# Heads' probabilities in a graph network: hi and lo blocks in one buffer, one transposing transfer of 4096 columns

## The chip, the cores and the metric

The kernel runs on one core of one Trainium2 chip. The metric is the device time of one execution in microseconds (us). The kernel before takes 1240.56 us, the median of three runs (1239.69 to 1240.86).

## What is computed

128 graphs of 128 nodes, each node with 256 features, pass four layers, each added to its input behind a layer norm and a ReLU: a graph attention (L0), a sum over neighbours (L1), an attention of eight heads (L2), and a second graph attention (L3). The change lies in L2:

```python
    def _L2_gnn_ref(h, adj, Wq, bq, Wk, bk, Wv, bv, Wo, bo):
        ...
        q = split_heads(h @ Wq.T + bq)
        k = split_heads(h @ Wk.T + bk)
        v = split_heads(h @ Wv.T + bv)
        scale = 1.0 / np.sqrt(D_HEAD)
        scores = jnp.einsum('bhqd,bhkd->bhqk', q, k) * scale
        mask = (adj == 0)[None, None, :, :]
        scores = jnp.where(mask, -jnp.inf, scores)
        attn = jax.nn.softmax(scores, axis=-1)
        out = jnp.einsum('bhqk,bhkd->bhqd', attn, v)
        out = out.transpose(0, 2, 1, 3).reshape(b, n, D_MODEL)
        return out @ Wo.T + bo
    ...
    h = jnp.maximum(_layernorm(x, axis=-1), 0.0)
    x = x + _L2_gnn_ref(h, adj, L2_gnn_Wq, L2_gnn_bq, L2_gnn_Wk, L2_gnn_bk, L2_gnn_Wv, L2_gnn_bv, L2_gnn_Wo, L2_gnn_bo)
```

## The kernel before

The 128 graphs are taken two at a time, as 64 groups. The work on a group is cut into small functions, one piece of one engine each, and spread over eight parts, 0 to 7. A loop of 71 turns (called slots here) runs on each engine: in slot t the engine does part p of group t - p, for all parts, in an order that is written out by hand in the function `slot` of that engine. So eight groups are under way at once, and each engine always executes its own list from top to bottom; a wait in one piece holds up all that stands behind it on that engine. Engines meet through semaphores, one per piece (`..._done`).

Numbers are kept in float32 and multiplied as pairs of float16: a value is rounded to a hi part by one engine, and the difference from the float32 value is rounded to a lo part by another. A product is then three matmuls (`triple`, L397 to L399: hi by hi, hi by lo, lo by hi). TensorE wants its left operand with rows and columns exchanged; for this the SyncE queue (SP) issues transposing transfers from one buffer to another, both in the core's own memory.

For the heads, in one slot and for one group (part 5): ScalarE (ACT) takes the exponentials of four banks of scores of 512 columns each, and `keep_head_0` to `keep_head_3` (L1132 to L1143) round them into `head_hi`. VectorE (DVE) then subtracts, `split_head_0` to `split_head_3` (L870 to L882), into `head_lo`. ACT ends with `keep_head_3`, and DVE ends with `split_head_3` on the same bank. On SP `move_heads_hi` (L355) waits for `keep_head_3` and moves `head_hi`, 2048 columns, to `head_t_hi`; next `move_heads_lo` (L359) waits for `split_head_3` and moves `head_lo` to `head_t_lo`. Later in the slot TensorE (PE) multiplies these by the values: `head_sum_1` waits for both transfers and for the values, and `head_sum_0` follows it. Then DVE inverts the sums of the rows (L895, L886), scales (L899, L890), ACT rounds (L1151, L1147), DVE subtracts (L908, L904) into `mix_rows`, SP moves these to `mix_t` (L363), and PE projects them.

All buffers between the engines exist twice and are used in turn by even and odd groups. The list of SP in one slot is: load the rows of a coming group (`load_x`, L314, 256 KB), the two transfers of the heads, `move2` (L351, rows for queries, keys and values), `move0` (L345, rows for L0), `move_out` (L363), `move3` (L367, rows for L3), and the store of a finished group (`store_x`, L371). `load_x` first waits until the store that freed its buffer has landed, and the rows it loads are read by DVE in the same slot (`stats0`, L731).

Of the kernel before, what the change touches and what calls it, by code (L numbers as in the profile page):

```python
# [6 lines left out]
F16 = mybir.dt.float16  # L7
# [33 lines left out]
def build(nc, x_in, adj, adj_t, w0, w0_t, a0, w_i, w_j, b1, w_q, w_k, b_qk, w_v, b_v, w_o, b_o, w3, w3_t, a3, out):  # L41
# [7 lines left out]
    with ctx:  # L49
# [82 lines left out]
        v_hi = pair("v_hi", [P, GROUP, HEADS, DH + 1], F16)  # L132
        v_lo = pair("v_lo", [P, GROUP, HEADS, DH + 1], F16)
        head_nmax = pair("head_nmax", [P, QUADS, GROUP * KC], F32)
        head_hi = pair("head_hi", [P, QUADS, BANK], F16)
        head_lo = pair("head_lo", [P, QUADS, BANK], F16)
        head_t_hi = pair("head_t_hi", [P, QUADS * GROUP * KC, P], F16)
        head_t_lo = pair("head_t_lo", [P, QUADS * GROUP * KC, P], F16)
        head_inv = pair("head_inv", [P, GROUP, HEADS], F32)

        mix_rows = pair("mix_rows", [P, 2, GROUP, D], F16)
# [114 lines left out]
        split_head_2_done = sem("split_head_2_done")  # L256
        keep_head_3_done = sem("keep_head_3_done")
        split_head_3_done = sem("split_head_3_done")
        move_heads_hi_done = [sem(f"move_heads_hi_done_{k}") for k in range(2)]
        move_heads_lo_done = [sem(f"move_heads_lo_done_{k}") for k in range(2)]  # L260
        head_sum_0_done = sem("head_sum_0_done")
        invert_heads_0_done = sem("invert_heads_0_done")
# [45 lines left out]
        @block.sync  # L308
        def _(sp):
            def rows(w):  # L310
                return w.rearrange("(c p) n -> p c n", p=P)

            def load(g):
                return sp.dma_start(x[g % XBUF][:, :, :], x_groups[g])  # L314

            load(0).then_inc(x_moved[0 % XBUF], 16)
            sp.dma_start(w0t_f[:, :], w0_t).then_inc(w0_loaded, 16)
            sp.dma_start(a0_f[:, :], a0).then_inc(w0_loaded, 16)
            sp.dma_start(w0_f[:, :, 0:F0], rows(w0)).then_inc(w0_loaded, 16)
            sp.dma_start(bqk[:, :], b_qk).then_inc(bias_loaded, 16)  # L320
            sp.dma_start(b1_row[:, :], b1.partition_broadcast(P)).then_inc(bias_loaded, 16)
            sp.dma_start(bo_row[:, :], b_o.partition_broadcast(P)).then_inc(bias_loaded, 16)
            sp.dma_start(bv_col[:, :], b_v).then_inc(w_loaded["o"], 16)
            sp.dma_start(w_f[:, :, COL_WO:COL_WO + D], rows(w_o)).then_inc(w_loaded["o"], 16)
            sp.dma_start(a3_f[:, :, :], rows(a3)).then_inc(w_loaded["3"], 16)
            sp.dma_start(w3t_f[:, :, :], rows(w3_t)).then_inc(w_loaded["3"], 16)
            sp.dma_start(w_f[:, :, COL_W3:COL_W3 + D], rows(w3)).then_inc(w_loaded["3"], 16)
            sp.dma_start(w_f[:, :, COL_WJ:COL_WJ + D], rows(w_j)).then_inc(w_loaded["j"], 16)
            sp.dma_start(w_f[:, :, COL_WI:COL_WI + D], rows(w_i)).then_inc(w_loaded["i"], 16)
            load(1).then_inc(x_moved[1 % XBUF], 16)  # L330
            sp.dma_start(w_f[:, :, COL_WQ:COL_WQ + D], rows(w_q)).then_inc(w_loaded["q"], 16)
            sp.dma_start(w_f[:, :, COL_WK:COL_WK + D], rows(w_k)).then_inc(w_loaded["k"], 16)
            sp.dma_start(w_f[:, :, COL_WV:COL_WV + D], rows(w_v)).then_inc(w_loaded["v"], 16)
            for g in range(2, XBUF):
                load(g).then_inc(x_moved[g % XBUF], 16)
            def load_x(g):
                if g < XBUF:
                    return
                if g >= 11:
                    sp.wait_ge(x_moved[(g - 11) % XBUF], 32 * ((g - 11) // XBUF) + 32)  # L340
                load(g).then_inc(x_moved[g % XBUF], 16)

            def move0(g):
                sp.wait_ge(rows_lo0_done, g + 1)
                sp.dma_start(h0_t[g % 2][:, :, :], h0_rows[g % 2][:, :, :, :].rearrange("p h b d -> p (h b d)"), transpose=True).then_inc(move0_done[g % 2], 16)  # L345

            def move2(g):
                sp.wait_ge(rows_lo2_done, g + 1)
                if g >= 2:
                    sp.wait_ge(make_value_done, g - 1)  # L350
                sp.dma_start(h2_t[g % 2][:, :, :], h2_rows[g % 2][:, :, :, :].rearrange("p h b d -> p (h b d)"), transpose=True).then_inc(move2_done[g % 2], 16)  # L351

            def move_heads_hi(g):
                sp.wait_ge(keep_head_3_done, g + 1)
                sp.dma_start(head_t_hi[g % 2][:, :, :], head_hi[g % 2][:, :, :].rearrange("p a n -> p (a n)"), transpose=True).then_inc(move_heads_hi_done[g % 2], 16)  # L355

            def move_heads_lo(g):
                sp.wait_ge(split_head_3_done, g + 1)
                sp.dma_start(head_t_lo[g % 2][:, :, :], head_lo[g % 2][:, :, :].rearrange("p a n -> p (a n)"), transpose=True).then_inc(move_heads_lo_done[g % 2], 16)  # L359

            def move_out(g):
                sp.wait_ge(split_out_0_done, g + 1)
                sp.dma_start(mix_t[g % 2][:, :, :], mix_rows[g % 2][:, :, :, :].rearrange("p h b d -> p (h b d)"), transpose=True).then_inc(move_out_done[g % 2], 16)  # L363

            def move3(g):
                sp.wait_ge(rows_lo3_done, g + 1)
                sp.dma_start(h3_t[g % 2][:, :, :], h3_rows[g % 2][:, :, :, :].rearrange("p h b d -> p (h b d)"), transpose=True).then_inc(move3_done[g % 2], 16)  # L367

            def store_x(g):
                sp.wait_ge(update3_0_done, g + 1)  # L370
                sp.dma_start(out_groups[g], x[g % XBUF][:, :, :]).then_inc(x_moved[g % XBUF], 16)  # L371

            def slot(at):
                at(0, load_x)
                at(5, move_heads_hi)
                at(5, move_heads_lo)
                at(3, move2)
                at(0, move0)
                at(5, move_out)
                at(6, move3)  # L380
                at(7, store_x)

            run(slot)
            for k in range(XBUF):
                sp.wait_ge(x_moved[k], 32 * ((graph_groups - 1 - k) // XBUF) + 32)

        @block.tensor
        def _(pe):
# [173 lines left out]
            def head_sum_0(g):  # L562
                for h in range(HEADS):
                    c, a = h // QUADS, h % QUADS
                    j = (a * GROUP + 0) * KC + c
                    last = triple(sh0_ps[:, h * (DH + 1):(h + 1) * (DH + 1)], head_t_hi[g % 2][:, j, :], head_t_lo[g % 2][:, j, :], v_hi[g % 2][:, 0, h, :], v_lo[g % 2][:, 0, h, :],
                                  start=True, stop=True)
                last.then_inc(head_sum_0_done, 1)

            def head_sum_1(g):  # L570
                pe.wait_ge(move_heads_hi_done[g % 2], 16 * (g // 2) + 16)
                pe.wait_ge(move_heads_lo_done[g % 2], 16 * (g // 2) + 16)
                pe.wait_ge(split_value_done, g + 1)
                for h in range(HEADS):
                    c, a = h // QUADS, h % QUADS
                    j = (a * GROUP + 1) * KC + c
                    last = triple(sh1_ps[:, h * (DH + 1):(h + 1) * (DH + 1)], head_t_hi[g % 2][:, j, :], head_t_lo[g % 2][:, j, :], v_hi[g % 2][:, 1, h, :], v_lo[g % 2][:, 1, h, :],
                                  start=True, stop=True)
                last.then_inc(head_sum_1_done, 1)

# [87 lines left out]
        def _(dve):  # L668
# [198 lines left out]

            def split_head_0(g):
                dve.wait_ge(keep_head_0_done, g + 1)
                dve.tensor_tensor(head_lo[g % 2][:, 0, :], sc0_ps[:, :], head_hi[g % 2][:, 0, :], ALU.subtract).then_inc(split_head_0_done, 1)  # L870

            def split_head_1(g):
                dve.wait_ge(keep_head_1_done, g + 1)
                dve.tensor_tensor(head_lo[g % 2][:, 1, :], sc1_ps[:, :], head_hi[g % 2][:, 1, :], ALU.subtract).then_inc(split_head_1_done, 1)  # L874

            def split_head_2(g):
                dve.wait_ge(keep_head_2_done, g + 1)
                dve.tensor_tensor(head_lo[g % 2][:, 2, :], sc2_ps[:, :], head_hi[g % 2][:, 2, :], ALU.subtract).then_inc(split_head_2_done, 1)  # L878

            def split_head_3(g):  # L880
                dve.wait_ge(keep_head_3_done, g + 1)
                dve.tensor_tensor(head_lo[g % 2][:, 3, :], sc3_ps[:, :], head_hi[g % 2][:, 3, :], ALU.subtract).then_inc(split_head_3_done, 1)  # L882

            def invert_heads_0(g):
                dve.wait_ge(head_sum_0_done, g + 1)
# [126 lines left out]
        def _(act):  # L1012
# [116 lines left out]

            def keep_head_0(g):  # L1130
                act.wait_ge(head_exp_0_done, g + 1)
                act.activation(head_hi[g % 2][:, 0, :], sc0_ps[:, :], ACT.Copy).then_inc(keep_head_0_done, 1)  # L1132

            def keep_head_1(g):
                act.wait_ge(head_exp_1_done, g + 1)
                act.activation(head_hi[g % 2][:, 1, :], sc1_ps[:, :], ACT.Copy).then_inc(keep_head_1_done, 1)

            def keep_head_2(g):
                act.wait_ge(head_exp_2_done, g + 1)
                act.activation(head_hi[g % 2][:, 2, :], sc2_ps[:, :], ACT.Copy).then_inc(keep_head_2_done, 1)  # L1140

            def keep_head_3(g):
                act.activation(head_hi[g % 2][:, 3, :], sc3_ps[:, :], ACT.Copy).then_inc(keep_head_3_done, 1)  # L1143

            def keep_out_0(g):
                act.wait_ge(head_norm_0_done, g + 1)
# [198 lines left out]
```

## Time and profile before

| | |
|---|---|
| median of three runs | 1240.56 us |
| the profiled execution: time | 1239.11 us |
| the profiled execution: span from first to last instruction | 1237.3 us |
| busy: DVE, ACT, PE, POOL | 92%, 90%, 90%, 67% of the span |
| granted clock of TensorE, mean | 0.983 of full speed |
| transfers issued by SP, their share of the 16 DMA engines | 70.2% |

All times in the views are microseconds from the start of the span, of this one execution. A timeline lists instructions with start and length; on SP the length is the time that issuing the transfer took, not the transfer. How long a transfer is under way stands as "to landing", counted from the start of its issue. Square brackets behind an instruction give the idle time of its engine just before it and what ended it.

### The profile page before, as it was taken

To read this page: it belongs to the slowest core of one execution; us is meant where nothing else is said; L and a number is where in the kernel's file an instruction comes from. 1 tells how busy PE (TensorE), PEld (TensorE's weight loads), DVE (VectorE), ACT (ScalarE), POOL (GpSimd) and SP (SyncE) were. 2 spreads that over 40 slices of the span, in tenths; PEclk is the share of its full clock that TensorE was granted. 3 is DMA by queue.
4 is the path that set the end of the run, shared out by engine and by line. 5 is a ranking of instruction groups with operands and counts; after the bars stand their busy time and mean duration, and the time that the engine had idled before them with its cause. 6 is when DMAs were issued, how large, how long until landed. Compare 5 with 4: busy or idle time off the path is not lost.

```text
span 1237.3 us, 39816 instructions
## 1 busy us (share of the span) xinstructions
PE 1114.0 (90%) x15256; PEld 921.2 (74%) x15256; DVE 1135.2 (92%) x3549; ACT 1107.4 (90%) x3337; POOL 828.1 (67%) x966
## 2 busy tenths in 40 slices
PE   3688999999999999999999999999999999999875
PEld 2466787777778777877877777777787778778753
DVE  3599999999999999999999999999999999999962
ACT  2489999999999999999999999999999999999862
POOL 2577777767777776767677677767777776777511
PEclk9899999999999999999999999999999999999986
DMA  6135787776787678777767777887787688867752
GB/s 197 35 78 121 138 136 138 156 159 131 149 158 151 130 159 159 140 137 163 152 129 159 154 142 138 160 155 136 148 155 145 140 154 152 143 144 154 140 120 52
DMA packets 575934, 173.33 MB, mean 140 GB/s; under 512 B 539648, under 2 KB 575744, under 8 KB 575744
## 3 DMA queue, kind: packets, MB, share of 16 engines
q1 hardware_dynamic: 574976, 170.46, 70.2%
q8 instruction: 121, 1.98, 0.7%
q14 instruction: 69, 0.57, 0.1%
q10 hardware_dynamic: 768, 0.33, 0.1%
HBM read 19.73 MB, written 16.78 MB: 30 GB/s over the span
## 4 chain that ended last, share of the span: by engine, by line
DVE 51%; ACT 31%; PE 7%; DMA 5%; issue 4%; SPq 1%; POOL 1%; POOLq 0%; DVEq 0%
ACT ps L1116 5%; ACT ps L1128 5%; DVE head_nmax L856 3%; ACT relu L1035 3%; DVE agg_lo L803 3%; DVE agg_lo L809 3%; DVE query_lo L844 3%; DMA mix_t<-mix_rows 3%; ACT relu L1155 2%; DVE head_lo L870 2%; DVE key_lo L848 2%; DVE head_lo L882 2%; DVE head_lo L878 2%; DVE head_lo L874 2%; ACT relu L1158 2%
## 5 line engine op out<-in xcount | busy, mean ns | idle before, releaser
L397 PE MATMUL ps<-w_hi,h_t 128*128 128x256 f16 (+2 forms) x768 | 189.1, 258 | 13.0 <-DMA h_t<-h_rows 12.7
L398 PE MATMUL ps<-w_lo,h_t 128*128 128x256 f16 (+2 forms) x768 | 188.5, 257 | 0.0
L399 PE MATMUL ps<-w_hi,h_t 128*128 128x256 f16 (+2 forms) x768 | 188.4, 257 | 0.0
L1254 POOL TENSOR_TENSOR rstd<-vareps,minus_half 128x2 f32<-128x2 f32 x64 | 44.9, 702 | 148.0 <-DVE vareps L795 148.0
L397 PE MATMUL ps<-w_hi,agg_hi 128*128 128x256 f16 x512 | 140.5, 274 | 0.0
L398 PE MATMUL ps<-w_lo,agg_hi 128*128 128x256 f16 x512 | 140.1, 274 | 0.0
L399 PE MATMUL ps<-w_hi,agg_lo 128*128 128x256 f16 x512 | 140.0, 273 | 0.0
L399 PE MATMUL ps<-h_t,w_lo 128*128 128x256 f16 x512 | 139.9, 273 | 0.0
L397 PE MATMUL ps<-h_t,w_hi 128*128 128x256 f16 x512 | 139.9, 273 | 0.0
L398 PE MATMUL ps<-h_t,w_hi 128*128 128x256 f16 x512 | 139.8, 273 | 0.0
L1288 POOL TENSOR_TENSOR rstd<-vareps,minus_half 128x2 f32<-128x2 f32 x64 | 44.9, 701 | 121.4 <-DVE vareps L932 121.4
L637 PE MATMUL ps<-g,prob_t 128*128 128x256 f32 x256 | 74.9, 416 | 25.7 <-ACT prob_t L1186 25.6
L397 PEld LDWEIGHTS ps<-w_hi,h_t 128*128 128x128 f16 x768 | 75.4, 98 | 24.1 <-DMA h_t<-h_rows 9.7
L397 PE MATMUL ps<-v_hi,head_t_hi 128*128 128x33 f16 x1024 | 83.9, 177 | 3.7 <-DVE v_lo L852 1.9
L399 PE MATMUL ps<-v_hi,head_t_lo 128*128 128x33 f16 x1024 | 83.8, 177 | 0.0
L398 PE MATMUL ps<-v_lo,head_t_hi 128*128 128x33 f16 x1024 | 83.8, 177 | 0.0
L397 PEld LDWEIGHTS ps<-v_hi,head_t_hi 128*128 128x128 f16 x1024 | 80.0, 96 | 4.2 <-issue 4.2
L1267 POOL TENSOR_TENSOR x<-x,deg_b 128x512 f32<-128x512 f32 x64 | 81.6, 1275 | 0.0
L398 PEld LDWEIGHTS ps<-w_lo,h_t 128*128 128x128 f16 x768 | 75.9, 99 | 7.2
L397 PE MATMUL ps<-w_hi,mix_t 128*128 128x256 f16 x256 | 70.9, 277 | 11.4 <-DMA mix_t<-mix_rows 11.3
L1276 POOL TENSOR_TENSOR x<-x,out_bias 128x512 f32<-128x512 f32 x64 | 81.2, 1269 | 0.0
L399 PEld LDWEIGHTS ps<-w_hi,h_t 128*128 128x128 f16 x768 | 75.3, 98 | 7.1
(187 smaller groups left out, 5086.9 us busy)
## 6 DMA issues: line engine op xcount, KB each, us to landing
x<-in_x SPq DMA_DIRECT2D x64, 256.0 KB, 3.2
out<-x SPq DMA_DIRECT2D x64, 256.0 KB, 2.3
h_t<-h_rows SPq DMA_TRANSPOSE x192, 3.0
head_t_hi<-head_hi SPq DMA_TRANSPOSE x64, 4.7
head_t_lo<-head_lo SPq DMA_TRANSPOSE x64, 4.1
mix_t<-mix_rows SPq DMA_TRANSPOSE x64, 3.3
w_f<-in_w_o SPq DMA_DIRECT2D x1, 256.0 KB, 4.5
w3t_f<-in_w_t SPq DMA_DIRECT2D x1, 256.0 KB, 4.3
```

The source lines that it names most:

```text
L397: pe.matmul(o, lh, rh, start=start, stop=False)
L398: pe.matmul(o, lh, rl, start=False, stop=False)
L399: return pe.matmul(o, ll, rh, start=False, stop=stop)
L637: last = pe.matmul(s3_ps[:, b * D:(b + 1) * D], prob_t3[g % 2][:, b * P:(b + 1) * P], g3[g % 2][:, b, 0:D], start=True, stop=True)
L803: dve.tensor_tensor(agg_lo[g % 2][:, 0, :], ag0_ps[:, :], agg_hi[g % 2][:, 0, :], ALU.subtract).then_inc(split_agg_0_done, 1)
L809: dve.tensor_tensor(agg_lo[g % 2][:, 1, :], ag1_ps[:, :], agg_hi[g % 2][:, 1, :], ALU.subtract)
L1116: last = act.activation(sc1_ps[:, j * P:(j + 1) * P], sc1_ps[:, j * P:(j + 1) * P], ACT.Exp, bias=head_nmax[g % 2][:, 1, j:j + 1])
L1128: act.activation(sc3_ps[:, j * P:(j + 1) * P], sc3_ps[:, j * P:(j + 1) * P], ACT.Exp, bias=head_nmax[g % 2][:, 3, j:j + 1])
L1254: pool.tensor_tensor(rstd1[g % 2][:, :], vareps1[g % 2][:, :], minus_half[:, :], ALU.pow).then_inc(power1_done, 1)
L1267: pool.tensor_tensor(x[g % XBUF][:, :, :], x[g % XBUF][:, :, :], deg_b1[:, :].unsqueeze(1).to_broadcast([P, GROUP, D]), ALU.add).then_inc( ...
L1276: pool.tensor_tensor(x[g % XBUF][:, :, :], x[g % XBUF][:, :, :], out_bias[:, :].unsqueeze(1).to_broadcast([P, GROUP, D]), ALU.add)
L1288: pool.tensor_tensor(rstd3[g % 2][:, :], vareps3[g % 2][:, :], minus_half[:, :], ALU.pow).then_inc(power3_done, 1)
```

## The change

`head_hi` and `head_lo` become the two halves of one buffer, `head_half`, of 128 rows by 2 by 4 by 512 float16 values; `head_t_hi` and `head_t_lo` become the two halves of `head_t`. ACT and DVE write, and PE reads, the same values in the same order at other addresses. `move_heads_hi` and its semaphore are gone; `move_heads_lo`, which waits for `split_head_3`, now moves both halves, 4096 columns, with one transfer. PE waits for one semaphore of the heads in place of two. The diff, with one of the four pieces of ACT and DVE each:

```diff
@@ -132,10 +132,8 @@
-        head_hi = pair("head_hi", [P, QUADS, BANK], F16)
-        head_lo = pair("head_lo", [P, QUADS, BANK], F16)
-        head_t_hi = pair("head_t_hi", [P, QUADS * GROUP * KC, P], F16)
-        head_t_lo = pair("head_t_lo", [P, QUADS * GROUP * KC, P], F16)
+        head_half = pair("head_half", [P, 2, QUADS, BANK], F16)
+        head_t = pair("head_t", [P, 2 * QUADS * GROUP * KC, P], F16)
...
-            def move_heads_hi(g):
-                sp.wait_ge(keep_head_3_done, g + 1)
-                sp.dma_start(head_t_hi[g % 2][:, :, :], head_hi[g % 2][:, :, :].rearrange("p a n -> p (a n)"), transpose=True).then_inc(move_heads_hi_done[g % 2], 16)
-
             def move_heads_lo(g):
                 sp.wait_ge(split_head_3_done, g + 1)
-                sp.dma_start(head_t_lo[g % 2][:, :, :], head_lo[g % 2][:, :, :].rearrange("p a n -> p (a n)"), transpose=True).then_inc(move_heads_lo_done[g % 2], 16)
+                sp.dma_start(head_t[g % 2][:, :, :], head_half[g % 2][:, :, :, :].rearrange("p h a n -> p (h a n)"), transpose=True).then_inc(move_heads_lo_done[g % 2], 16)
...
             def slot(at):
                 at(0, load_x)
-                at(5, move_heads_hi)
                 at(5, move_heads_lo)
...
             def head_sum_1(g):
-                pe.wait_ge(move_heads_hi_done[g % 2], 16 * (g // 2) + 16)
                 pe.wait_ge(move_heads_lo_done[g % 2], 16 * (g // 2) + 16)
                 pe.wait_ge(split_value_done, g + 1)
...
-                dve.tensor_tensor(head_lo[g % 2][:, 3, :], sc3_ps[:, :], head_hi[g % 2][:, 3, :], ALU.subtract).then_inc(split_head_3_done, 1)
+                dve.tensor_tensor(head_half[g % 2][:, 1, 3, :], sc3_ps[:, :], head_half[g % 2][:, 0, 3, :], ALU.subtract).then_inc(split_head_3_done, 1)
...
-                act.activation(head_hi[g % 2][:, 3, :], sc3_ps[:, :], ACT.Copy).then_inc(keep_head_3_done, 1)
+                act.activation(head_half[g % 2][:, 0, 3, :], sc3_ps[:, :], ACT.Copy).then_inc(keep_head_3_done, 1)
```

On SP, one slot of the middle of the program, from the store of one group to the next move for L0, stands before as follows; in brackets are the semaphores that the row waits for.

```order
L371 DMA out<-x 128x2x256 [waits update3_0_done]
L314 DMA x<-in_x 128x2x256 [waits x_moved_0]
L355 DMA_TRANSPOSE head_t_hi<-head_hi 128x16x128 [waits keep_head_3_done]
L359 DMA_TRANSPOSE head_t_lo<-head_lo 128x16x128 [waits split_head_3_done]
L351 DMA_TRANSPOSE h_t<-h_rows 128x8x128 [waits make_value_done,rows_lo2_done]
L345 DMA_TRANSPOSE h_t<-h_rows 128x8x128 [waits rows_lo0_done]
```

The same place of SP in the changed kernel, where line numbers are smaller by 3 to 7:

```order
L364 DMA out<-x 128x2x256 [waits update3_0_done]
L311 DMA x<-in_x 128x2x256 [waits x_moved_0]
L352 DMA_TRANSPOSE head_t<-head_half 128x32x128 [waits split_head_3_done]
L348 DMA_TRANSPOSE h_t<-h_rows 128x8x128 [waits make_value_done,rows_lo2_done]
L342 DMA_TRANSPOSE h_t<-h_rows 128x8x128 [waits rows_lo0_done]
```

Two rows of 16 blocks have become one row of 32, and the first thing that SP waits for behind the load of `x` is now DVE's subtraction, not ACT's rounding.

On PE, the place where the heads' sums of the first group begin, behind the last sums of L0 (`gat_sum0`, L469), before:

```order
L469 MATMUL ps<-g_0,prob_t_0 128x128 [waits split_value_done,keep_probs0_done]
L469 MATMUL ps<-g_0,prob_t_0 128x128
L397 MATMUL ps<-v_hi,head_t_hi 128x33 [waits split_value_done,move_heads_lo_done_0,move_heads_hi_done_0]
L398 MATMUL ps<-v_lo,head_t_hi 128x33
L399 MATMUL ps<-v_hi,head_t_lo 128x33
```

And in the changed kernel:

```order
L461 MATMUL ps<-g_0,prob_t_0 128x128 [waits split_value_done,keep_probs0_done]
L461 MATMUL ps<-g_0,prob_t_0 128x128
L389 MATMUL ps<-v_hi,head_t 128x33 [waits split_value_done,move_heads_lo_done_0]
L390 MATMUL ps<-v_lo,head_t 128x33
L391 MATMUL ps<-v_hi,head_t 128x33
```

The order of PE is the same; its wait for the hi half is gone, since the one semaphore that is left stands for both halves.

## Rows read from the trace of the kernel before

**Rows 1.** The page: busy time of each engine, and the chain that ended last.

```profile
PE 1114.0 (90%) x15256; PEld 921.2 (74%) x15256; DVE 1135.2 (92%) x3549; ACT 1107.4 (90%) x3337; POOL 828.1 (67%) x966
DVE 51%; ACT 31%; PE 7%; DMA 5%; issue 4%; SPq 1%; POOL 1%; POOLq 0%; DVEq 0%
```

**Rows 2.** Timeline of SP in one slot: start, length of the issue, line, transfer.

```profile
612.78 0.58 SPq L371 DMA_DIRECT2D out<-x  x1
613.40 0.48 SPq L314 DMA_DIRECT2D x<-in_x  x1
613.93 2.70 SPq L355 DMA_TRANSPOSE head_t_hi<-head_hi  x1
616.67 1.74 SPq L359 DMA_TRANSPOSE head_t_lo<-head_lo  x1
620.75 1.23 SPq L351 DMA_TRANSPOSE h_t<-h_rows  x1
```

**Rows 3.** Timeline of ACT, DVE and PE in the same slot: start, length, line.

```profile
613.08 0.74 ACT L1143 ACTIVATE head_hi<-ps 128x512 f16<-128x512 f32 x1
614.56 0.68 DVE L882 TENSOR_TENSOR head_lo<-ps,head_hi 128x512 f16<-128x512 f32 x1
...
623.23 0.18 PE L397 MATMUL ps<-v_hi,head_t_hi 128*128 128x33 f16 x1
624.03 0.20 DVE L895 RECIPROCAL head_inv<-ps 128x8 f32<-128x8 f32 x1
626.25 0.42 DVE L908 TENSOR_TENSOR mix_rows<-ps,mix_rows 128x256 f16<-128x256 f32 x1 [0.46 <-ACT mix_rows L1151]
627.62 0.27 PE L397 MATMUL ps<-h_t,w_hi 128*128 128x256 f16 x1
```

**Rows 4.** The page, transfers by kind: count, median us from issue to landing.

```profile
h_t<-h_rows SPq DMA_TRANSPOSE x192, 3.0
head_t_hi<-head_hi SPq DMA_TRANSPOSE x64, 4.7
head_t_lo<-head_lo SPq DMA_TRANSPOSE x64, 4.1
```

**Rows 5.** Timeline of SP, heads' transfers of an early, two middle and a late slot.

```profile
93.87 1.61 SPq L355 DMA_TRANSPOSE head_t_hi<-head_hi  x1
...
129.12 1.84 SPq L355 DMA_TRANSPOSE head_t_hi<-head_hi  x1
...
1045.67 2.07 SPq L355 DMA_TRANSPOSE head_t_hi<-head_hi  x1
...
1063.61 2.12 SPq L355 DMA_TRANSPOSE head_t_hi<-head_hi  x1
1065.77 3.48 SPq L359 DMA_TRANSPOSE head_t_lo<-head_lo  x1
...
1117.55 2.56 SPq L355 DMA_TRANSPOSE head_t_hi<-head_hi  x1
```

**Rows 6.** L359 asked alone, issues at 95.5 and at 1065.8: ns of issue; landing.

```profile
L359 SPq DMA_TRANSPOSE head_t_lo<-head_lo x1: 2007/2007/2007, 95.5 to 95.5; - x1
DMA to landing us min/median/max: 4.0/4.0/4.0
...
L359 SPq DMA_TRANSPOSE head_t_lo<-head_lo x1: 3480/3480/3480, 1065.8 to 1065.8; - x1
DMA to landing us min/median/max: 6.5/6.5/6.5
```

**Rows 7.** Waits of DVE from 330 to 1030: us in total, times, longest.

```profile
DVE stats L731 <- DMA x<-in_x: 0.8, 3, 0.4
```

**Rows 8.** Waits from 1166 to 1176, among the last slots.

```profile
PE ps L397 <- DMA head_t_lo<-head_lo: 1.8, 1, 1.8
```

**Rows 9.** Timeline of DVE in that slot.

```profile
1168.12 0.68 DVE L882 TENSOR_TENSOR head_lo<-ps,head_hi 128x512 f16<-128x512 f32 x1
...
1175.77 0.19 DVE L895 RECIPROCAL head_inv<-ps 128x8 f32<-128x8 f32 x1
```

More of the change, by code:

```diff
@@ L258, in build @@
         split_head_3_done = sem("split_head_3_done")
-        move_heads_hi_done = [sem(f"move_heads_hi_done_{k}") for k in range(2)]
         move_heads_lo_done = [sem(f"move_heads_lo_done_{k}") for k in range(2)]
@@ L565, in head_sum_0 @@
                     j = (a * GROUP + 0) * KC + c
-                    last = triple(sh0_ps[:, h * (DH + 1):(h + 1) * (DH + 1)], head_t_hi[g % 2][:, j, :], head_t_lo[g % 2][:, j, :], v_hi[g % 2][:, 0, h, :], v_lo[g % 2][:, 0, h, :],
+                    last = triple(sh0_ps[:, h * (DH + 1):(h + 1) * (DH + 1)], head_t[g % 2][:, j, :], head_t[g % 2][:, QUADS * GROUP * KC + j, :], v_hi[g % 2][:, 0, h, :], v_lo[g % 2][:, 0, h, :],
                                   start=True, stop=True)
@@ L576, in head_sum_1 @@
                     j = (a * GROUP + 1) * KC + c
-                    last = triple(sh1_ps[:, h * (DH + 1):(h + 1) * (DH + 1)], head_t_hi[g % 2][:, j, :], head_t_lo[g % 2][:, j, :], v_hi[g % 2][:, 1, h, :], v_lo[g % 2][:, 1, h, :],
+                    last = triple(sh1_ps[:, h * (DH + 1):(h + 1) * (DH + 1)], head_t[g % 2][:, j, :], head_t[g % 2][:, QUADS * GROUP * KC + j, :], v_hi[g % 2][:, 1, h, :], v_lo[g % 2][:, 1, h, :],
                                   start=True, stop=True)
@@ L869, in split_head_0 @@
                 dve.wait_ge(keep_head_0_done, g + 1)
-                dve.tensor_tensor(head_lo[g % 2][:, 0, :], sc0_ps[:, :], head_hi[g % 2][:, 0, :], ALU.subtract).then_inc(split_head_0_done, 1)
+                dve.tensor_tensor(head_half[g % 2][:, 1, 0, :], sc0_ps[:, :], head_half[g % 2][:, 0, 0, :], ALU.subtract).then_inc(split_head_0_done, 1)
             def split_head_1(g):
                 dve.wait_ge(keep_head_1_done, g + 1)
-                dve.tensor_tensor(head_lo[g % 2][:, 1, :], sc1_ps[:, :], head_hi[g % 2][:, 1, :], ALU.subtract).then_inc(split_head_1_done, 1)
+                dve.tensor_tensor(head_half[g % 2][:, 1, 1, :], sc1_ps[:, :], head_half[g % 2][:, 0, 1, :], ALU.subtract).then_inc(split_head_1_done, 1)
             def split_head_2(g):
                 dve.wait_ge(keep_head_2_done, g + 1)
-                dve.tensor_tensor(head_lo[g % 2][:, 2, :], sc2_ps[:, :], head_hi[g % 2][:, 2, :], ALU.subtract).then_inc(split_head_2_done, 1)
+                dve.tensor_tensor(head_half[g % 2][:, 1, 2, :], sc2_ps[:, :], head_half[g % 2][:, 0, 2, :], ALU.subtract).then_inc(split_head_2_done, 1)
             def split_head_3(g):
                 dve.wait_ge(keep_head_3_done, g + 1)
-                dve.tensor_tensor(head_lo[g % 2][:, 3, :], sc3_ps[:, :], head_hi[g % 2][:, 3, :], ALU.subtract).then_inc(split_head_3_done, 1)
+                dve.tensor_tensor(head_half[g % 2][:, 1, 3, :], sc3_ps[:, :], head_half[g % 2][:, 0, 3, :], ALU.subtract).then_inc(split_head_3_done, 1)
             def invert_heads_0(g):
@@ L1131, in keep_head_0 @@
                 act.wait_ge(head_exp_0_done, g + 1)
-                act.activation(head_hi[g % 2][:, 0, :], sc0_ps[:, :], ACT.Copy).then_inc(keep_head_0_done, 1)
+                act.activation(head_half[g % 2][:, 0, 0, :], sc0_ps[:, :], ACT.Copy).then_inc(keep_head_0_done, 1)
             def keep_head_1(g):
                 act.wait_ge(head_exp_1_done, g + 1)
-                act.activation(head_hi[g % 2][:, 1, :], sc1_ps[:, :], ACT.Copy).then_inc(keep_head_1_done, 1)
+                act.activation(head_half[g % 2][:, 0, 1, :], sc1_ps[:, :], ACT.Copy).then_inc(keep_head_1_done, 1)
             def keep_head_2(g):
                 act.wait_ge(head_exp_2_done, g + 1)
-                act.activation(head_hi[g % 2][:, 2, :], sc2_ps[:, :], ACT.Copy).then_inc(keep_head_2_done, 1)
+                act.activation(head_half[g % 2][:, 0, 2, :], sc2_ps[:, :], ACT.Copy).then_inc(keep_head_2_done, 1)
             def keep_head_3(g):
-                act.activation(head_hi[g % 2][:, 3, :], sc3_ps[:, :], ACT.Copy).then_inc(keep_head_3_done, 1)
+                act.activation(head_half[g % 2][:, 0, 3, :], sc3_ps[:, :], ACT.Copy).then_inc(keep_head_3_done, 1)
             def keep_out_0(g):
```

## The prediction

> **What bounds the kernel now.** I read the page first, then the timelines of one slot in the middle, then what was asked of single transfers. The page shows DVE busy for 92% of the span and ACT and PE for 90% each, and its chain that ended last runs for 51% on DVE and 31% on ACT; transfers hold 5% of it [rows 1]. So the loop goes at the pace of a ring of DVE and ACT, and a transfer costs only where its landing ends a wait. The pace is even: the heads' first transfer is issued at 1045.67 and again at 1063.61, 17.94 us later, while from 129.12 to 1117.55 there are 55 slots in 988.43 us, 17.97 us each [rows 5]. All that disturbs the middle of the program thus comes to 55 x 0.03 = 1.7 us.
>
> The reader is to see next how far the heads' transfers are from what needs them. In the slot shown, hi is issued at 613.93 and lo at 616.67 [rows 2]; with lo's 4.1 us [rows 4] both are there at 620.8. PE begins the heads' sums at 623.23, and no transfer stands in its row as what ended its idle time [rows 3]. There are 2.4 us to spare.
>
> **The change, part by part.** *The start moves.* The one transfer waits for `split_head_3`, which ends at 614.56 + 0.68 = 615.24 [rows 3]. Between the end of hi's issue, 613.93 + 2.70 = 616.63, and the start of lo's lie 0.04 us [rows 2]; so I put the issue at 615.28: 1.35 us after hi before, 1.39 us ahead of lo before. `keep_head_3` ended at 613.82 [rows 3], so the added wait on SP is about 1.4 us. What is queued behind it on SP is `move2`, which is issued only at 620.75 [rows 2].
>
> *The transfer of 4096 columns.* The trace shows none of this size. From below: in the early slot, where little else is under way, hi starts at 93.87, lo at 95.53 [rows 5], and lo lands 4.0 us later [rows 6]; the 4096 columns together take 95.53 + 4.0 - 93.87 = 5.7 us from the first issue. By growth: 1024 columns take 3.0 us and lo's 2048 take 4.1 [rows 4], which is 1.1 us for each further 1024, so 4.1 + 2 x 1.1 = 6.3 us. From above: as if the two halves went end to end, 4.7 + 4.1 = 8.8 us [rows 4]. I take 6.0, between the first two, since those rows are the nearest: the same bytes on the same queue, and rows that differ by size alone. It lands at 615.28 + 6.0 = 621.3, 0.5 us later than before, and 1.9 us ahead of PE at 623.23.
>
> *What covers it.* The cover is 1.9 us plus what DVE can still absorb. DVE's first row that needs the sums is at 624.03, with no idle time before it, but DVE sits idle for 0.46 us ahead of L908 [rows 3], so a delay up to 0.46 is taken up there. Up to a landing at 623.23 + 0.46 = 623.69, a transfer of 8.4 us, the ring does not move. The worst slot that I show has lo at 6.5 us in place of 4.0 [rows 6], with the issue alone 3.48 us long [rows 5]: 2.5 us more. Added to 6.0 this is 8.5, over by 0.1 in such a slot; a few of them cost a few tenths in all, and I count them at nothing.
>
> *SP itself.* Before, the two issues take 2.70 + 1.74 = 4.44 us. One of 32 blocks takes, by growth from 1.23 (8 blocks) to 1.74 (16 blocks) [rows 2], 1.74 + 2 x 0.51 = 2.8 us, and as the upper bound 4.44. SP is then free between 618.1 and 619.7, ahead of `move2` at 620.75. If that cover went, `move2` lands 3.0 us after its issue [rows 4], at 623.8, and PE first needs it at 627.62 [rows 3]: 3.9 us to spare. Cost nothing. The wait that PE loses was not one that anything ended on, gain nothing; ACT and DVE write the same number of elements.
>
> *The load of x.* It is issued at 613.40, just ahead of hi [rows 2]; now nothing follows it for 1.4 us. DVE waited for x three times between 330 and 1030, for 0.8 us in all [rows 7]. The gain is between 0 and those 0.8; I take 0.4.
>
> *The last slots.* There less work covers the transfer. In one of them PE waited 1.8 us for lo [rows 8]. The subtraction ends there at 1168.12 + 0.68 = 1168.80 [rows 9]; with 0.04 and 6.0 the one transfer lands at 1174.8. PE's sums precede DVE's row by about 0.8 us (623.23 to 624.03 [rows 3]), so PE began near 1175.77 - 0.8 = 1175.0 [rows 9]: no change. Were it disturbed by the same 2.5 us, DVE would be 2.3 us late. Between 0 and 2.3 I take 0.3.
>
> The sum is -0.4 + 0.3 = -0.1 us on 1239.11, the profiled execution (span 1237.3 and 1.8 around it), so 1239.0. That execution lies 1.45 us under the median of the three runs, 1240.56, against which the result will stand: 1240.5.
>
> **The rivals.** *The landing outlasts its cover (slower).* The hi half no longer travels while DVE still subtracts, and if one transfer of 32 blocks is no faster than two end to end, it lands at 615.28 + 8.8 = 624.1, past 623.69 by 0.4 us. This would be paid in nearly every slot: 61 x 0.4 = 24 us, so 1265. It decides at 8.4 us from issue to landing; just under that only the disturbed slots pay, some 2 us each, which is how 1244 to 1250 would come about. For it: hi's median of 4.7 us and issues up to 3.48 us long show that the queue is often held up. Against it: the early slot's 5.7 us for the same bytes [rows 5, 6]. The Trainium skill (DMA: Bandwidth & Descriptors, Rules for kernel authors) says for the overlap of transfers with work to issue a transfer early and to wait for it late; the change issues half of the bytes 1.35 us later and so goes against it. By that rule the late start is lost time; by these rows it is lost out of a spare time that was 2.4 us, which is why I leave the sum as it is and give the rival a chance.
>
> *One transfer is cheaper, and something gains from it (faster).* The rows give each transfer a fixed part of 3.0 - 1.1 = 1.9 us [rows 4], of which one is dropped in each slot, and SP issues for up to 1.7 us less. If every disturbance of the middle went with it (1.7 us) and PE's wait of the last slots too (1.8), the time would be 1240.5 - 3.5 = 1237.0. Against it: the chain runs over DVE and ACT, and neither waits for what is saved [rows 1, 3]. In the same section the Trainium skill advises to join small transfers into large ones; the rule fits the fixed part that the rows show, but these halves already are 512 KB each, and what it saves lies beside the ring.
>
> *The change doesn't do what it says.* The one row on SP could be carried out as two moves of 16 blocks. Both would start at 615.28 or after it, back to back as in the early slot, and land after the same 5.7 us: the same time as my forecast, so it has no chance of its own.
>
> **How the numbers follow.** About 0.2%, 2.5 us, is what a measurement of this kernel can tell from no change. The forecast, landing inside its cover, has 0.70, at 1240.5, with its own ends at 1.7 us less and 2.3 us more: 1238.8 to 1242.8, all but its edge within 0.2%. The first rival has 0.18 and is slower; the second 0.10 and is faster. The last 0.02 goes to a slower end of the forecast, where drain and disturbed slots add up. So faster 0.10, same 0.70, slower 0.20. The range: down to 1238.0 it takes in all of the forecast and the nearer half of the second rival; up to 1247 the part of the first rival in which only disturbed slots pay. Left out are about 0.05 below and 0.10 above.
>
> **What would show it.** Right: the one transfer issued about 1.35 us after where hi was, landing about 6 us later; the slot still 17.94 us; no row in which PE or DVE waits for `head_t` in the middle; `move2` issued at the same place in the slot. Wrong: an issue-to-landing median over 8.4 us with PE idle before the heads' sums and DVE's L908 no longer idle (first rival); or a shorter slot, or fewer waits for x and `mix_t` on the chain, worth over 2.5 us together (second rival). The forecast also falls if the issue of 32 blocks is so long that `move2` starts more than 3.9 us late.

## The result, and the profile after

| | before | after |
|---|---|---|
| median of 20 runs each, same chip | 1241.03 us | 1239.18 us |
| lowest to highest | 1239.47 to 1243.92 | 1237.07 to 1240.68 |
| ratio after to before | | 0.9982 [0.9975, 0.9988] |
| profiled execution: span | 1237.3 us | 1238.7 us |

The change makes the kernel 1.85 us shorter by the medians, 0.15% of 1241.03; the ratio in the table gives 0.18%. No change, with 1240.5 us, was forecast; the result lies 1.3 us under that, inside the range of 1238.0 to 1247.0, and just inside the 0.2% that counted as the same. The two profiled executions stand the other way round than the medians: that of before is one of its shortest, that of after (1240.52 us) one of its longest. The spans of these two are therefore not compared by themselves below; their slots are.

The page of the changed kernel answers to [rows 1, 4]: busy time, the chain that ended last, and three kinds of transfer with their median from issue to landing.

```profile
PE 1116.6 (90%) x15256; PEld 923.7 (75%) x15256; DVE 1132.5 (91%) x3549; ACT 1106.7 (89%) x3337; POOL 826.5 (67%) x966
DVE 52%; ACT 30%; PE 7%; DMA 5%; issue 4%; SPq 2%; POOL 0%; POOLq 0%; DVEq 0%
...
x<-in_x SPq DMA_DIRECT2D x64, 256.0 KB, 2.9
h_t<-h_rows SPq DMA_TRANSPOSE x192, 3.1
head_t<-head_half SPq DMA_TRANSPOSE x64, 6.4
```

The ring of DVE and ACT still sets the pace. The heads' transfer takes 6.4 us, where hi took 4.7 and lo 4.1. The load of x stands at 2.9 us; the page of before has 3.2 for it.

SP's timeline in the same slot as [rows 2]:

```profile
613.08 0.58 SPq L364 DMA_DIRECT2D out<-x  x1
613.70 0.49 SPq L311 DMA_DIRECT2D x<-in_x  x1
615.30 4.05 SPq L352 DMA_TRANSPOSE head_t<-head_half  x1
620.79 1.23 SPq L348 DMA_TRANSPOSE h_t<-h_rows  x1
```

Behind the load of x nothing is issued for 615.30 - 613.70 - 0.49 = 1.11 us; before, hi followed 0.05 us behind it. The issue of 32 blocks holds SP for 4.05 us, and still `move2` starts where it did, at 620.79.

The timelines of DVE and PE in that slot answer to [rows 3]:

```profile
614.59 0.68 DVE L873 TENSOR_TENSOR head_half<-ps,head_half 128x512 f16<-128x512 f32 x1
...
624.07 0.20 DVE L886 RECIPROCAL head_inv<-ps 128x8 f32<-128x8 f32 x1
...
626.27 0.42 DVE L899 TENSOR_TENSOR mix_rows<-ps,mix_rows 128x256 f16<-128x256 f32 x1 [0.45 <-ACT mix_rows L1142]
```

```profile
623.26 0.18 PE L389 MATMUL ps<-v_hi,head_t 128*128 128x33 f16 x1
```

From the subtraction to the reciprocal 9.48 us pass, before 9.47; the 0.45 us of idle time ahead of L899 are still there. The transfer lies beside the ring.

What ended idle time between 330 and 1030, in us in total, times, longest; the same stretch as [rows 7], and a row of DVE's waits for x, were there one, would stand here:

```profile
DVE mix_rows L899 <- ACT mix_rows L1142: 17.2, 38, 0.5
...
PEld ps L389 <- DMA head_t<-head_half: 0.8, 1, 0.8
DVE head_inv L886 <- PE ps L391: 0.7, 1, 0.7
```

In this stretch DVE no longer waits for x, though the chain still runs over three of its loads (issued at 416.33, 972.60 and 989.72). The two other profiles of the change, taken below, have one such wait each, of 0.2 and 0.3 us. Once DVE waits 0.7 us for sums of the heads, and the chain shows at which transfer (start, length):

```profile
830.27 8.76 DMA head_t<-head_half
```

This is the one slot of the middle in which the transfer outlasted the 8.4 us of cover.

### The profile page after: what moved, and what is told of

Its sections match the earlier page's. It is cut to its first block, busy times and chain, and to the rows that moved or that the text cites. A ratio compares the mean times of both kernels' runs of the same rounds, so it can differ in the third digit from the quotient of the medians.

```text
span 1238.7 us, 39752 instructions
## 1 busy us (share of the span) xinstructions
PE 1116.6 (90%) x15256; PEld 923.7 (75%) x15256; DVE 1132.5 (91%) x3549; ACT 1106.7 (89%) x3337; POOL 826.5 (67%) x966
## 4 chain that ended last, share of the span: by engine, by line
DVE 52%; ACT 30%; PE 7%; DMA 5%; issue 4%; SPq 2%; POOL 0%; POOLq 0%; DVEq 0%
ACT ps L1107 5%; ACT ps L1119 5%; DVE head_nmax L847 3%; ACT relu L1026 3%; DVE agg_lo L794 3%; DVE agg_lo L800 3%; DVE query_lo L835 3%; DVE head_half L861 3%; DVE head_half L873 3%; DVE head_half L869 3%; DVE head_half L865 3%; DVE key_lo L839 3%; ACT relu L1146 2%; ACT relu L1149 2%; ACT relu L1017 2%
## 5 line engine op out<-in xcount | busy, mean ns | idle before, releaser
L389 PE MATMUL ps<-v_hi,head_t 128*128 128x33 f16 x1024 | 83.9, 177 | 5.5 <-DMA head_t<-head_half 3.6
L389 PEld LDWEIGHTS ps<-v_hi,head_t 128*128 128x128 f16 x1024 | 79.9, 96 | 6.5 <-DMA head_t<-head_half 4.2
L391 PE MATMUL ps<-v_hi,head_t 128*128 128x33 f16 x1024 | 83.8, 177 | 0.0
L390 PE MATMUL ps<-v_lo,head_t 128*128 128x33 f16 x1024 | 83.8, 177 | 0.0
```

The costliest lines, as they stand in the source:

```text
L389: pe.matmul(o, lh, rh, start=start, stop=False)
L390: pe.matmul(o, lh, rl, start=False, stop=False)
L391: return pe.matmul(o, ll, rh, start=False, stop=stop)
```

## The experiments

**The question.** The predicted sum of effects was near nothing, and 1.85 us were found. My theory then was that the later start gives them: the load of x is left alone for a moment, lands sooner, and DVE waits for it less. The rival was that the joining gives them: one transfer costs less than two.

**First set: before and after again, two transfers at the later place, and an early load of x alone.** The first two kernels are those of the case, run again for traces from one chip.

> The kernel before, unchanged, for a profile from the same chip as the next three. The slot in the middle of the program, taken from split_head_3 to split_head_3, was 17.93 us in its first profile and 17.91 in that of the change. If the 0.02 us are the change's own, 17.93 again here; if they are the chip's, the same slot as the changed kernel has on this chip.

> The changed kernel, unchanged. All theories expect what was measured: a ratio of 0.998 to before, within 0.0005 to 0.001, that is about 2 us less. A theory that the first difference was scatter expects 1.000. In the profile: no wait of DVE for x in the middle, the heads' transfer landing some 6.4 us after its issue, ahead of the heads' sums of PE.

The third keeps the joint buffer and the later start, and moves the halves with two transfers, one right behind the other:

```diff
-                sp.dma_start(head_t[g % 2][:, :, :], head_half[g % 2][:, :, :, :].rearrange("p h a n -> p (h a n)"), transpose=True).then_inc(move_heads_lo_done[g % 2], 16)
+                for h in range(2):
+                    sp.dma_start(head_t[g % 2][:, h * QUADS * GROUP * KC:(h + 1) * QUADS * GROUP * KC, :], head_half[g % 2][:, h, :, :].rearrange("p a n -> p (a n)"), transpose=True).then_inc(move_heads_lo_done[g % 2], 16)
...
-                pe.wait_ge(move_heads_lo_done[g % 2], 16 * (g // 2) + 16)
+                pe.wait_ge(move_heads_lo_done[g % 2], 32 * (g // 2) + 32)
```

> The changed kernel with the one transfer cut into two of 2048 columns, hi and lo, issued one behind the other at the same place, behind split_head_3. Theory A (the gain comes from the later start, which leaves the load of x alone for 1.4 us): as fast as the change, ratio 0.998 to before. Theory B (the gain comes from joining: one issue and one completion less): as before or slower, 1.000 to 1.002. Both: hi's issue now takes about 1.7 us rather than 2.3, and the second half lands 5.6 to 6.5 us after the first issue.

The fourth is the kernel before, with x loaded one slot earlier and nothing else changed:

```diff
-                at(0, load_x)
+                at(-1, load_x)
```

> The kernel before with one line changed: the load of x is issued one slot earlier for the next group, so that no DVE row can wait for it. Theory A (the load of x): most of the gain without joining anything, ratio 0.998 to 0.999, DVE's 0.8 us of waits for x in the middle gone. Theory B (joining): 1.000.

**Second set: the change with the early load.** The same edit in the changed kernel.

> The changed kernel with the load of x issued one slot earlier. Theory A (the change gained by clearing the way for the load of x): nothing more to gain, the ratio of the change alone, 0.998. Theory B (the change gained by joining, and the load of x is another matter): gains add up, 0.996 to 0.997.

**Third set: four of these once more on one chip**, to set their ratios side by side.

> The kernel before with the load of x one slot earlier, again, beside the three next ones on one chip. Theory A (what the change gained is the clear way for the load of x): 0.9965 to 0.9975 of before.

> The changed kernel with the load of x one slot earlier, again. Theory A: level with the kernel before that has the same early load, the two intervals overlapping, since the joined transfer adds nothing once DVE no longer waits for x. Theory B (joining itself gains): at least 0.001 below it.

> Two transfers of 2048 columns at the place of the lo transfer, again. Theory A: level with the change or up to 0.001 below it, since the start alone matters. Theory B: at least 0.001 above it.

> The changed kernel once more, on the chip of the three above: 0.9978 to 0.9982 of before. All theories agree on it; it is here to be set against the other three.

Measured: the kernel before again took 1241.8 us in its one run. The others follow, with ratios to the runs of the kernel before in the same set (20 beside the result, then 23, 12 and 35). A ratio is not the quotient of the two medians: for the change in the third set that would be 1237.63 / 1241.51 = 0.9969, so a tenth of a per cent is about as fine as these runs resolve.

| kernel | medians, us | ratio to before |
|---|---|---|
| the change | 1239.18; 1238.85; 1237.63 | 0.9982 [0.9975, 0.9988]; 0.9978 [0.9969, 0.9988]; 0.9977 [0.9966, 0.9987] |
| two transfers, later start | 1237.7; 1237.86 | 0.9973 [0.9964, 0.9982]; 0.9972 [0.9963, 0.9982] |
| before, early load of x | 1237.24; 1237.33 | 0.9966 [0.9953, 0.9978]; 0.9969 [0.996, 0.9979] |
| the change, early load of x | 1238.28; 1237.63 | 0.9971 [0.9958, 0.9983]; 0.9974 [0.9963, 0.9984] |

Two transfers at the later place gain as much as one; their intervals overlap, and both times the two stand lower. So the joining is not what gains. One line that loads x earlier gains at least as much without any of the change, and where the change is added to it nothing more comes. (Alone, the 0.9971 of the second set lies between what the two theories expected; the third set, with 0.9969 without and 0.9974 with the change side by side, decides.) That leaves the load of x as the place of the gain. The early load in the kernel before is also the best version found, ahead of the rest by less than the intervals tell apart.

The traces show the same. The span splits at `split_head_3` (the subtraction that the transfer waits for) of the fourth and of the 59th group: what lies ahead, 55 slots, and the rest. Each number is the difference of two starts on DVE's timeline, and the rest that of the span and the second:

| profiled execution | ahead | 55 slots | the rest |
|---|---|---|---|
| before, twice | 129.70; 129.63 | 988.42; 989.58 | 119.18; 120.79 |
| the change, three times | 130.50; 129.49; 130.42 | 986.57; 985.76; 985.42 | 121.63; 120.45; 122.16 |
| two transfers, twice | 130.66; 130.19 | 985.44; 985.82 | 118.80; 118.99 |
| before, early load, twice | 130.11; 130.00 | 985.27; 985.14 | 120.02; 119.06 |
| the change, early load, twice | 129.30; 130.77 | 985.26; 985.25 | 118.94; 119.08 |

The median slot is 17.91 us in every profile of this table but the first of before (17.93), the second of before included, so the change does not shorten the undisturbed slot. 55 times 17.91 are 985.05 us. Before, 3.4 and 4.5 us come on top; with the change 1.5, 0.7 and 0.4; with the early load 0.1 to 0.2. By the means the change gains 989.0 - 985.9 = 3.1 us in the middle; it loses 121.4 - 120.0 = 1.4 us behind it and 130.1 - 129.7 = 0.5 us ahead of it, where the kernels scatter by more than that. Left are 1.2 us, against 1.85 by the medians of 20 runs; five profiles don't fix it more closely. What they do show is the middle: each profile of before is over 1.8 us longer there than any of the others.

How the load of x costs time is to be seen in the second profile of before. The chain that ended last, from 130 to 1118, has these pieces of it (start, length):

```profile
343.93 4.35 DMA x<-in_x
416.47 3.97 DMA x<-in_x
632.03 4.02 DMA x<-in_x
668.00 4.24 DMA x<-in_x
686.15 4.76 DMA x<-in_x
866.04 4.38 DMA x<-in_x
1009.93 4.24 DMA x<-in_x
```

One of them on SP's timeline of the same kernel, and who waits for it on DVE's:

```profile
632.03 0.48 SPq L314 DMA_DIRECT2D x<-in_x  x1
632.62 3.22 SPq L355 DMA_TRANSPOSE head_t_hi<-head_hi  x1
```

```profile
636.15 0.43 DVE L731 BATCH_NORM_STATS2 stats<-x 128x6 f32<-128x256 f32 x1 [0.21 <-DMA x<-in_x]
```

Hi is issued 0.11 us after the load's issue has ended. The load lands 4.0 us after its issue, just ahead of DVE's row at 636.15, and DVE has idled for 0.21. The slots from 345.5, 417.5, 633.3, 669.6, 687.8, 867.6 and 1011.5, one for each of the seven loads, exceed 17.91 by 0.36, 0.52, 0.32, 0.26, 0.77, 0.39 and 0.23 us, 2.85 in all of the 4.5. Of the rest, 0.24, 0.30 and 0.29 us stand in slots behind transfers of the mixed rows (`mix_t`) that took 5.1 us. In the first profile of before, five loads of x account for 1.61 of its 3.4 us; in the three of the change three, two and one for 0.85, 0.57 and 0.35. So slot by slot 2.2 - 0.6 = 1.6 of the 3.1 us are seen behind loads of x. That the remainder comes from x too is shown only by the early load, under which it is gone as well; the way it takes is not shown. DVE's waits for x between 330 and 1030, which take in the same seven loads, give less:

```profile
DVE stats L731 <- DMA x<-in_x: 1.8, 5, 0.7
```

And the same view, DVE from 330 to 1030, of the kernel before with the early load, where it has this one line:

```profile
DVE mix_rows L908 <- ACT mix_rows L1151: 17.6, 39, 0.5
```

There none of the 55 slots exceeds 17.91 by more than 0.1 us. The row that says how long the load takes, from its page, tells nothing of this:

```profile
x<-in_x SPq DMA_DIRECT2D x64, 256.0 KB, 3.3
```

The load takes as long as in the second profile of before (3.3 us there too); nobody waits for it.

**The cover, measured by using it up.** In the second set two kernels put a further transfer, into a buffer that nobody reads, ahead of the heads' own: once 2048 columns, once 4096. The heads' transfer then starts later by the length of one issue. The forecast's cover of 8.4 us says from which landing on this is paid; the rival is that the landing already sets the pace of each slot. The edit for 2048 columns:

```diff
+        spare_t = sb("spare_t", [P, 1 * QUADS * GROUP * KC, P], F16)
...
             def move_heads_lo(g):
                 sp.wait_ge(split_head_3_done, g + 1)
+                if g >= 1:
+                    sp.wait_ge(spare_done, 16 * g)
+                sp.dma_start(spare_t[:, :, :], head_half[g % 2][:, 0, :, :].rearrange("p a n -> p (a n)"), transpose=True).then_inc(spare_done, 16)
```

> The changed kernel with a transfer of 2048 columns more, of the hi half into a buffer that nobody reads, issued just ahead of the heads' transfer; it adds work and leaves none out. The heads land 1.8 us later, 8.2 us after the first issue in a plain slot. My theory (a cover up to 8.4 us, then paid one for one): plain slots cost nothing, the disturbed ones 0.5 to 2 us each, 1242 to 1260. Rival (the landing already sets the pace of the slot): 1.8 us in each of 61 slots, 110 us more, 1350.

The kernel with 4096 columns sends both halves (`head_half[g % 2][:, :, :, :]`) into a buffer twice as large, and loads x early.

> The changed kernel with a transfer of 4096 columns more, of both halves into a buffer that nobody reads, ahead of the heads' transfer; it adds work and leaves none out. The heads land 3.7 us later, about 10.1 us after the first issue. My theory (cover of 8.4 us): 10.1 - 8.4 = 1.7 us in each of 61 slots, about 104 us more, 1343. Rival (the landing already sets the pace): 3.7 us in each slot, 226 us more, 1465.

Measured: 1280.13 us, 1.0305 [1.0288, 1.0322], and 1425.63 us, 1.1479 [1.1462, 1.1497]. Both fall between what my theory and the rival expected, the second nearer to the rival. SP's timeline with 2048 columns, and the chain that follows from it:

```profile
614.45 1.59 SPq L356 DMA_TRANSPOSE spare_t<-head_half  x1
616.08 4.45 SPq L357 DMA_TRANSPOSE head_t<-head_half  x1
```

```profile
614.45 1.59 SPq L356
616.03 0.04 issue
616.08 8.05 DMA head_t<-head_half
624.12 0.05 issue
624.17 0.19 PE ps L394
```

From the first issue to the landing 9.7 us pass here, and PE waits until the end. Its waits from 330 to 1030:

```profile
DVE head_inv L891 <- PE ps L396: 33.5, 31, 2.1
PE ps L394 <- DMA head_t<-head_half: 30.7, 31, 2.0
```

The median distance of the two issues is 1.67 us over 53 slots, and the page gives 7.4 us from the second issue to the landing, so 9.07 us in place of 6.4. The middle takes 1150.71 - 133.25 = 1017.46 us, 18.50 a slot (also the median slot), 0.59 more than 17.91. Hence the cover ends at 9.07 - 0.59 = 8.48 us. Had the landing set the pace from 6.4 us on, a slot would have cost 2.67 us more.

With 4096 columns the page reads as follows, the share of the chain by engine first:

```profile
DMA 32%; DVE 24%; SPq 20%; PE 20%; issue 2%; ACT 1%; POOL 0%; POOLq 0%; DVEq 0%
...
spare_t<-head_half SPq DMA_TRANSPOSE x64, 6.0
head_t<-head_half SPq DMA_TRANSPOSE x64, 7.2
```

The distance of the issues is 4.08 us (median of 47), so 4.08 + 7.2 = 11.28 us. The middle takes 1279.51 - 140.00 = 1139.51 us, 20.72 a slot, 2.81 more. That ends the cover at 11.28 - 2.81 = 8.47 us. Two sizes give the same limit, and behind it every microsecond is paid in full: ACT has 1% of the chain and transfers with SP's issues make half of it. What missed in my expectation of both was the landing: behind another transfer it takes 7.2 to 7.4 us, and I had put it lower.

## Why the prediction was right or wrong

**The start.** Put at 0.04 us behind the end of `split_head_3`: 614.59 + 0.68 = 615.27, and the issue stands at 615.30. As forecast. The later start goes against the rule of the Trainium skill (DMA: Bandwidth & Descriptors, Rules for kernel authors) to issue early and wait late. For the heads' transfer that costs nothing in the middle but one slot; for x, which had no spare time, following the rule by one slot is what gained most (0.9966 and 0.9969). Rule and trace agree once each transfer is asked for its spare time.

**The length.** I took 6.0 us between 5.7 and 8.8; the median is 6.4, the shortest 5.5, and the longest 8.8. The growth from 1024 to 2048 columns, which gave 6.3, was the nearer row than the early slot's two transfers.

**The cover.** 8.4 us forecast, 8.47 and 8.48 measured. The rule that DVE's idle time ahead of L908 counts as cover holds: without its 0.46 us the limit would have been 7.95. The disturbed slots, counted at nothing, came to one, with 8.76 us in the profile after. The first rival needed a landing of 8.8 us in nearly every slot and is out.

**SP's own time.** By growth 2.8 us, 4.44 as the bound; it took 4.05. The bound was near, the value taken was not: it grew from lo's 1.74 us, where hi, of the same size, had taken 2.70 in the same slot [rows 2]. The cost was nothing all the same, since `move2` starts at 620.79 and SP is free from 619.35 on.

**The load of x: the step that failed by its size.** The mechanism was the one named: behind the load nothing follows for a while. Its gain was put between 0 and 0.8 us, and 0.4 taken. The runs showed 3.1 us for the middle, 1.6 of them in the very slots behind loads of x. Two faults lie in the bound. It was DVE's idle time in 39 of the 64 slots, of one execution; and it was idle time only. In that very profile the slots show what it misses: its chain has five loads of x, and the slots behind them exceed 17.91 by 0.34, 0.54, 0.22, 0.23 and 0.28 us, 1.61 in all, twice the 0.8. Also the base slot of 17.94 us, read between two issues, hid half of what was there: against 17.91 the middle held 3.4 us, not 1.7, though about 1.1 of these is that profile's own median slot of 17.93. And the execution was a quiet one; the next profile of before had 4.5.

**The end of the program.** Between 0 and 2.3 us, taken as 0.3. The profile after has PE waiting 3.0 us in the slot where it waited 1.8 before [rows 8], and DVE 1.04 (waits from 1160 to 1185, then DVE's timeline):

```profile
PE ps L389 <- DMA head_t<-head_half: 3.0, 1, 3.0
...
DVE head_inv L886 <- PE ps L391: 1.0, 1, 1.0
```

```profile
1175.77 0.21 DVE L886 RECIPROCAL head_inv<-ps 128x8 f32<-128x8 f32 x1 [1.04 <-PE ps L391]
```

The transfer took 7.2 us there, so it was disturbed by 1.2 against the 6.0 assumed. All behind the 59th group costs the change 1.4 us in the mean, within the bounds and over the value taken; but the longer of the two profiles of before (120.79) lies over the shortest of the change (120.45), so this size is loose. That it was paid for the transfer alone is not shown: with x loaded early the same transfer took 6.5 and 6.7 us, and the rest was as short as with two transfers (118.94 and 119.08). Why the three profiles of the change alone end later stays open.

**The second rival.** Its 1237.0 us asked that all disturbance of the middle vanish and PE's wait of the end too. The first nearly happened, the second did not, and neither came from its reason: two transfers do as well as one. The Trainium skill's advice in the same section, to join small transfers into large ones, brought nothing for halves of 512 KB: 0.9977 [0.9966, 0.9987] joined, 0.9972 [0.9963, 0.9982] in two.

**The chances.** Two of three ratios of the change, 0.9978 and 0.9977, lie just beyond 0.2%, so faster and the same were about equally near; and the intervals, some 0.1% to either side, tell all three from no change. The 0.10 for faster was too small, because the gain of the one step that could gain was capped too low. That the time still lay 1.3 us from the forecast is in part luck: the kernel before came out 0.5 us over the 1240.56 that the forecast stood on, and the gain of the middle, 2.7 us over the 0.4 taken, was in part set off by the end, 1.1 over the 0.3. Of the change itself, 1.85 us, the forecast had 0.1.

## What to carry to other kernels

When a transfer is moved, ask of its neighbours on the queue, too, which of them has no spare time; what the neighbour costs is read from the slots that are longer than the median slot behind its pieces of the chain, not from the idle time of the engine that waits. Take the base of a loop from the median of its slots, and look at a second execution before a term is capped. A load with no spare time can be issued a turn earlier, where a buffer is free, instead of being spared by moving what follows it: here that gained no less, with one line.

## What the runs showed of the hardware that was not expected

How long the issue of a transposing transfer holds SP varies at one and the same size, so single rows don't show how it grows: 1.23 us for 8 blocks, but 1.74 and 2.70 for two transfers of 16 in one slot [rows 2] (medians of 2.02 for lo and 2.27 for hi over the program), and 4.05 for 32. Two of 16, one right behind the other, are a little shorter than one of 32:

```profile
615.28 3.54 SPq L353 DMA_TRANSPOSE head_t<-head_half  x2
```

This is SP's timeline of the kernel with two transfers at the later place; over its 64 slots the median is 3.77 us, against 4.04 for the one transfer.

A transfer of 4096 columns right behind another transposing one landed 7.4 us (behind 2048 columns) and 7.2 us (behind 4096) after its issue, against 6.4 where none is issued just ahead of it (medians).

In the kernel with 4096 extra columns the granted clock was 0.90 in the mean, against 0.98 for the change. Stretches of 2 us of one slot, with busy time of PE, weight loads, DVE, ACT and POOL, then the granted clock, and last the DMA share and GB/s:

```profile
646.00:648.00 2.00, 1.73 (x14) 1.18 (x11) 2.00 (x6) 2.00 (x7) 1.92 (x3) 1.00 1.41 67
648.00:650.00 2.00, 0.00 (x0) 0.00 (x0) 0.44 (x2) 2.00 (x10) 1.89 (x3) 1.00 1.26 286
650.00:652.00 2.00, 1.92 (x52) 1.76 (x53) 1.11 (x5) 0.48 (x2) 0.00 (x0) 0.87 0.89 197
652.00:654.00 2.00, 2.00 (x12) 1.37 (x10) 2.00 (x9) 1.93 (x8) 0.00 (x0) 0.50 0.00 0
654.00:656.00 2.00, 2.00 (x12) 1.66 (x11) 1.59 (x5) 2.00 (x7) 1.93 (x2) 0.77 0.72 137
656.00:658.00 2.00, 2.00 (x21) 1.79 (x19) 2.00 (x9) 1.88 (x4) 1.06 (x3) 1.00 0.77 174
```

PE has no row from 648 to 650, while it waits for the heads; the clock is still at its upper level, 2.4 GHz. It falls when PE is at work again, stands at 0.50, the lower level of 1.2 GHz, from 652 to 654, and is back two stretches later. So in this slot a wait of 2.4 us is followed by a few microseconds of work at half the clock. In the slot's length that is not to be seen: the two kernels with an extra transfer give the same cover, though one had a clock of 0.96 and the other of 0.90.
